# VectorE's subtraction of the turned head sums, moved into the following place behind that place's maxima

## The edit

`turn_low` is taken out of VectorE's list of extras at its own place j, and is issued one place later, j + 1, behind `maxima(n, j + 1)` and ahead of `low(n, j)`. So the subtraction of turn 1 goes from place 0 to place 1, and that of turn 0 from place 2 to place 3, in each of the 15 passes. The instruction, its wait, its semaphore and the programs of the other engines are the same. The two turns after the last pass are not touched.

```diff
                     if n < LAST:
                         maxima(n, j)
+                    for slot, kind, k in misc_of(n):
+                        if kind == "turn" and slot == j - 1:
+                            turn_low(1 if r == 1 else 0, k, TURNS[n] + 2 - k, misc_index(n, kind, k))
                     if j and n < LAST:
                         low(n, j - 1)
                     elif n and j == 0:
...
                         if kind == "xmax":
                             activation_scale(misc_index(n, kind, k))
-                        if kind == "turn":
-                            turn_low(1 if r == 1 else 0, k, TURNS[n] + 2 - k, misc_index(n, kind, k))
                         if kind == "out":
```

## The computation

```python
kv_c = xn @ W_kv_down                       # 64 latents per token
k    = concat(kv_c @ W_k_nope, rope(kv_c @ W_k_rope))   # 4 key heads
v    = kv_c @ W_v
q    = concat(q_c @ W_q_nope, rope(q_c @ W_q_rope))     # 16 query heads, q_c = xn @ W_q_down
attn = softmax(mask(q @ k.T * scale))       # causal, 1024 x 1024 per head
out  = (attn @ v) @ W_o
```

## The kernel as it stood

| what | value |
|---|---|
| executions | 709.28, 708.5, 709.09 us; median 709.09 us |
| profiled execution: span | 704.9 us; its own whole time is not given apart. The median is 4.2 us above the span |
| TensorE matmul busy | 622.8 us (88%) |
| VectorE busy | 534.4 us (76%) |
| GpSimd busy | 477.0 us (68%) |
| ScalarE busy | 460.4 us (65%) |
| packets of the DMA queue of SyncE | 79.6% of 16 engines' span |
| passes 0 to 31 | from about 90 us to about 641 us of the span |

### Profiler output for the unedited kernel

The page is one execution under the profiler, slowest core; times in us unless marked ns, Lnnn a source line. Parts: engine busy times, 40 slices in busy tenths (PEclk is TensorE's granted clock), DMA queues, the critical chain, the costliest instruction groups (busy, mean ns, idle before and its releaser), DMA issues.

```text
span 704.9 us, 15757 instructions
## 1 busy us (share of the span) xinstructions
PE 622.8 (88%) x6279; PEld 486.1 (69%) x6282; DVE 534.4 (76%) x822; ACT 460.4 (65%) x715; POOL 477.0 (68%) x256
## 2 busy tenths in 40 slices
PE   7989888768989989998998998999899989985956
PEld 5666566557867678776876786778678867774635
DVE  6734889965667968786877777878778777875896
ACT  3465755666766757675768767767687677764754
POOL 2478499955577687768877777877797878710226
PEclk9687999999999999999999999999999999997979
DMA  9773975688898998999989998999799879796003
GB/s 260 255 236 125 225 153 95 109 156 169 206 165 150 159 166 162 147 163 186 181 137 157 156 149 150 165 178 168 131 165 157 151 132 162 134 153 106 9 1 119
DMA packets 323607, 108.32 MB, mean 154 GB/s; under 512 B 305808, under 2 KB 314576, under 8 KB 323408
## 3 DMA queue, kind: packets, MB, share of 16 engines
q1 hardware_dynamic: 322752, 106.74, 79.6%
q10 hardware_dynamic: 784, 0.59, 0.3%
HBM read 21.30 MB, written 10.49 MB: 45 GB/s over the span
## 4 chain that ended last, share of the span: by engine, by line
PE 40%; DVE 27%; ACT 11%; issue 10%; DMA 6%; POOL 5%; SPq 1%; POOLq 0%; DVEq 0%; ACTq 0%
PE psum L1066 37%; DVE small L869 10%; DVE p_src L877 6%; ACT psum L685 5%; DMA pt<-p_src 4%; ACT p_src L679 2%; DMA acc<-in_L_attn_x 2%; DVE o_lo L901 2%; DVE hid L1046 1%; ACT o_hi L667 1%; DVE small L1015 1%; POOL res L540 1%; DVE acc L768 1%; DVE acc L907 1%; PE psum L1267 1%
## 5 line engine op out<-in xcount | busy, mean ns | idle before, releaser
L679 ACT ACTIVATE p_src<-psum,small 128x1024 f16<-128x1024 f32 (+7 forms) x256 | 183.3, 742 | 177.9 <-DVE small L869 177.8
L869 DVE TENSOR_REDUCE small<-psum 128x1 f32<-128x1024 f32 (+7 forms) x256 | 186.3, 748 | 35.0 <-PE psum L1066 34.6
L877 DVE TENSOR_TENSOR p_src<-psum,p_src 128x1024 f16<-128x1024 f32 (+2 forms) x192 | 182.3, 949 | 33.0 <-ACT psum L685 32.5
L685 ACT ACTIVATE psum<-psum,small 128x1024 f32<-128x1024 f32 (+7 forms) x256 | 178.0, 718 | 0.0
L1066 PE MATMUL psum<-k_hi,q_hi 128*128 128x512 f32 (+2 forms) x384 | 159.2, 415 | 20.5 <-DVE p_src L877 10.1
L1066 PE MATMUL psum<-kv_tok,pt 128*128 128x65 f16 (+1 forms) x3456 | 144.3, 197 | 30.6 <-DVE p_src L877 16.7
L1066 PEld LDWEIGHTS psum<-kv_tok,pt 128*128 128x128 f16 x3456 | 121.4, 99 | 71.0 <-issue 35.3
L473 POOL TENSOR_TENSOR q_swap<-q_raw,sin_sb 32x1024 f32<-32x1024 f32 x32 | 75.8, 2370 | 97.7 <-ACT q_raw L613 97.1
L1066 PE MATMUL psum<-k_hi,q_lo 128*128 128x512 f32 (+2 forms) x384 | 133.8, 348 | 0.0
L1066 PE MATMUL psum<-k_lo,q_hi 128*128 128x512 f32 (+2 forms) x384 | 133.3, 347 | 0.0
L1066 PEld LDWEIGHTS psum<-k_hi,q_hi 128*128 128x128 f32 x384 | 75.6, 197 | 29.3 <-issue 12.7
(11 more groups left out here) (160 smaller groups left out, 924.4 us busy)
## 6 DMA issues: line engine op xcount, KB each, us to landing
pt<-p_src SPq DMA_TRANSPOSE x288, 3.5
wq_split<-w_split SPq DMA_DIRECT2D x4, 1024.0 KB, 5.0
k_rotated<-k_split SPq DMA_DIRECT2D x8, 512.0 KB, 3.4
wq<-wq_split SPq DMA_DIRECT2D x16, 256.0 KB, 4.0
acc<-in_L_attn_x SPq DMA_DIRECT2D x4, 512.0 KB, 7.7
ffn_t<-in_L_attn_W_o SPq DMA_DIRECT2D x1, 2048.0 KB, 19.4
k_hi<-k_rotated SPq DMA_DIRECT2D x8, 256.0 KB, 4.4
k_lo<-k_rotated SPq DMA_DIRECT2D x8, 256.0 KB, 4.9
```

The costliest lines, as they stand in the source:

```text
L679: ins = act.activation(p_src[u][:, 0, at:at + w], psum[:, COLS[i]:COLS[i] + w], ACT.Exp, bias=nb)
L685: ins = act.activation(ps, ps, ACT.Exp, bias=nb)
L869: dve.tensor_reduce(sm["mcol"][:, NT * (n % 2) + i:NT * (n % 2) + i + 1], psum[:, COLS[i]:COLS[i] + (i + 1) * P], AX.X, ALU.max, negate=True)\
L877: dve.tensor_tensor(p_src[u][:, 1, :], psum[:, o:o + WIDE[u]], p_src[u][:, 0, :], ALU.subtract)\
```

## Forecast, written ahead of the run

The prediction took TensorE as the bound, reached by VectorE's stalls for ScalarE's copy mainly in r = 3 passes. Terms 9.6 + 4.8 + 3.6 + 0.5 = 18.5 us, off 709.1, gave 690.6 us; range 686 to 700.

## On the chip

| kernel | executions | median |
|---|---|---|
| changed | 692.73, 687.88, 692.3, 691.28 us | 691.79 us |
| before, same chip | 4, from 708.5 to 711.04 us | 709.18 us |

The account below looks back on a forecast made before the run.

Parts of the forecast that it names:

- Pass 19: Pass with r = 3: earlier maxima cut TensorE's waits for small weights, 2.4 us; with passes 15, 23, 27, 9.6 us.
- Passes 7 and 11: VectorE reaches the keys' last step earlier, so GpSimd starts the next query earlier: 1.8 us each, 3.6 us (bounds 1.5, 4.4).
- Pass 3: Same chain as pass 19 up to TensorE's wait at tile 0's values: 2.4 us, estimated between 1.4 and 3.0.
- Pass 31: Same chain as pass 19 up to TensorE's 3.01 us wait at tile 0's values: 2.4 us, an estimate.
- the r = 1 passes: Seven passes: VectorE gets ahead, but TensorE gives back only fractions after pass 29: 0.5 us (bounds 0 and 2).
- rival A: Transposes land too late for the earlier readers: 1.3 us lost in six passes, 698.4 us; chance 0.19.
- the share as a ceiling: DMA share 0.92 in pass 19 taken as a full resource: pass shortened to 16.0 us only, whole time 696.6 us.
- B: Pass 19: the wait only changes its name, VectorE standing at maxima 3 for scores 3; 709 us, chance 0.05.
- C: Passes with r = 1: subtraction comes behind the wait for scores, `low` 2 0.61 us late; 713.4 us, chance 0.03.
- D: VectorE's lead also ends what is left of TensorE's 27.9 us outside the first passes: 23 us gain, 686 us; chance 0.05.

Follow-up runs that it names:

- Experiments 1: Kernel before with only one turn's subtraction moved one place later: turn 0 alone 693.76 us (ratio 0.9768), turn 1 alone 703.51 us (0.9929).
- experiment 2: Kernel before with both subtractions moved in one kind of pass only: r = 3 alone 692.61 us (ratio 0.9765), r = 1 alone ratio 0.9954.
- the second: Profile of the changed kernel run once more, unaltered, on another chip: 687.67 us, ratio 0.9700 to the kernel before.
- the third: Profile of the changed kernel run again, unaltered, beside the kernel with two repairs: 690.74 us, ratio 0.9743 to the kernel before.
- experiment 6: Changed kernel with the later groups' low keys subtracted by VectorE instead of GpSimd: 685.87 us, ratio 0.9645 to the kernel before.
- experiment 5: Kernel before, VectorE's order old, with only the second batch row's keys stored and loaded earlier in SyncE's queue: 707.67 us, ratio 0.9980.
- Experiment 4: Changed kernel with the second batch row's first keys stored and loaded earlier in SyncE's queue: 685.57 us, ratio 0.9643 to the kernel before.
- experiments 3: Changed kernel with the subtractions put behind the following place's small weights instead of ahead of them: 692.09 us, ratio 0.9724 to the kernel before.
- both repairs: Changed kernel with the second batch row's keys loaded earlier and later low keys subtracted by VectorE: 683.13 us, ratio 0.9644 to the kernel before.

## Looking back

### Why the prediction was right, and where it was not

**Pass 19, step by step: right.** With 3.83 us added, the trace of the changed kernel has maxima 1 at 427.51 (forecast 427.55), turn 1's subtraction at 429.07 (429.07), `low` 0 at 429.67 (429.68), maxima 3 at 433.19 (433.3), turn 0's subtraction at 434.40 (434.5), `low` 2 at 435.00 (435.1), `low` 3 at 436.94 (437.0) and scores 0 of pass 20 at 438.31 (438.25). The pass gave 2.34 of the 2.4 us, and the three like it the same to 0.02 us, 9.35 us for a term of 9.6. Experiments 1 and 2 show that it is the subtractions of r = 3, and mostly turn 0's.

**Passes 7 and 11: the mechanism right, its size too low, and a loss behind it that I did not have.** The pairs gave 1.74 and 1.29 us in the profile, 1.35 and 1.45 in the second, 2.59 and 1.65 in the third, for 1.8 each. That GpSimd's chain behind the keys sets this was said; experiment 6 shows it. Counted from the start of pass 7, GpSimd's key step starts 2.24 us earlier (17.47 instead of 19.71), where I had 1.8, and the wait for `q_lo` ends 2.21 to 2.22 us earlier in all three profiles. TensorE comes to it 1.9 us earlier, where I had 0.8, so the wait shrinks only from 2.89 to 2.56. What is missing to 2.2 was lost behind the wait: the granted clock fell after it, in the kernel before too, but there a little later, from the second set of scores on (249.70), in the changed kernel from the second product on (248.91).

**Pass 3: this term failed.** I had taken 2.4 us, on the ground that its chain up to the wait is that of pass 19. That VectorE's order held pass 3 up is right, as experiment 5 shows, but not the size: once nothing else is late it is 3.55 us, above even my upper bound of 3.0, in part because TensorE also stood for `low` 0 there (0.85 us in experiment 5) and not for `low` 2 alone. And the profile gave 0.40 in pass 3 and 0.55 with pass 4, less than my lower bound of 1.4. The step that was missing is what is late next: the row of before with 2.41 us ahead of the first scores of pass 4 was TensorE waiting for keys, whose load stands in SyncE's queue behind transposes. When VectorE's stalls went, this wait grew to 4.86 us, which takes back 2.45 of the 3.55, and TensorE's busy time in pass 3 grew by 0.54 at the lower granted clock (0.87 for 0.96). Experiment 4 took the wait away, and passes 3 and 4 became 7.25 us shorter.

**Pass 31 and the r = 1 passes.** 2.10 us from pass 31 on for a term of 2.4. For r = 1 I had 0.5 us: the last of them gave 1.25, the five middle pairs 0.40 together, and passes 5 and 6 lost 1.87 in the profiled execution. That was pass 6, 20.42 us where 18.66 stood before: TensorE waited 2.71 us in it for a transpose, 1.57 before, and the granted clock was 0.92 behind. It is rival A's mechanism in one place. In the two other profiles pass 6 took 18.87 and 18.94 us, and the old order of VectorE shows the same loss in experiment 5 (20.12), so it goes with the execution and is not shown to be the change's. The five middle pairs vary as much: 0.40 us here, 1.93 in the second profile.

**The sum.** 9.35 + 1.74 + 1.29 + 0.55 + 2.10 + 1.25 + 0.40 - 1.87 = 14.8 us; with what lies ahead of pass 3 (0.62 later) and smaller passes it is the 14.1 of the spans. Without pass 6's loss it is near 16. The medians show 17.4, 3.3 more than the spans: the profiled execution of before was some 2.3 us under its median (an estimate), and that of the changed kernel 0.9 above its own. Against the one profile of before the three of the changed kernel give 14.1, 20.0 and 13.0 us; they start pass 3 at 133.19, 129.67 and 136.28. So the total came closer to the forecast than the terms did: pass 3's missing 2 us were partly made up by pass 29, and the rest is the variation between executions. That it came within 1.2 us is in part luck.

**The rivals.** A (transposes land late) did not happen as a whole: 9.1 us of waits against 8.6, with the longest one in pass 6 (2.71 us, where 1.57 stood before), and passes of 15.07 us with a DMA share of 1.03, where the share as a ceiling would have given 16.0. B (the wait changes its name) is right in kind, since VectorE now waits for scores 3, but for 0.71 us only, and pass 19 is not at 17.4. C (slower, through r = 1) is refuted by experiment 2: moving those alone gives 0.9954. D (larger) did not happen either; 12.2 of the 27.9 us are left, which is what the forecast left.

### What to carry to other kernels

When an engine in the middle of a chain stands for a result that nobody needs soon, put the work that others wait for ahead of the stalled instruction, and go only as far as its buffer allows: one place here gave 17 us, a second one for half of the instructions took 15 of them back. Where a gain is carried from one pass to a similar one, read in that pass which wait comes last after the stall is gone, queues of DMA issues included. A wait put down to "issue" ahead of the first use of an input can be the input's load: add its time from issue to landing to its issue, and compare. And read a difference between two profiles with care, since each is one execution.

### What the runs showed of the hardware

**The granted clock can fall behind a wait of TensorE, and such a wait then costs more than itself.** The first scores of pass 4 behind the wait of 4.86 us took 0.76 us, where the same matmul took 0.47 without that wait; the windows say that of the two levels, 1.2 and 2.4 GHz, the lower one was granted for a part of passes 3 and 4. The kernel before has it too: behind its 2.41 us the first product still took 0.47 us, and the one 0.83 us later 0.78. The windows of passes 3 and 4 in the kernel before, in the changed kernel, and in that with the keys earlier:

```profile
132.57:156.05 23.48, 16.77 (x158) 12.60 (x159) 16.41 (x24) 14.91 (x23) 16.11 (x8) 0.96 0.84 158
156.05:177.10 21.05, 19.25 (x196) 15.97 (x194) 12.09 (x19) 13.76 (x23) 12.57 (x6) 0.88 0.74 142
```

```profile
133.19:156.27 23.08, 17.31 (x178) 13.42 (x175) 16.67 (x24) 14.79 (x23) 19.77 (x9) 0.87 0.88 160
156.27:177.17 20.90, 18.89 (x196) 15.28 (x194) 12.09 (x18) 13.41 (x23) 8.70 (x5) 0.90 0.82 143
```

```profile
131.60:148.93 17.33, 16.32 (x196) 13.13 (x193) 16.64 (x24) 13.12 (x21) 14.17 (x7) 1.00 0.91 167
148.93:168.62 19.69, 16.67 (x178) 13.27 (x175) 12.09 (x20) 15.00 (x26) 13.62 (x7) 1.00 1.06 174
```

The wait was 4.86 us, and without it the two passes are 6.96 us shorter (43.98 to 37.02): TensorE is also busy 3.2 us less in them (36.20 to 32.99, 374 instructions in both) at a granted clock of 1.00 for 0.87 and 0.90. The length of the wait alone doesn't decide it. In pass 23 of experiment 5 the clock fell (0.87) with waits of 1.76 and 0.75 us, and the same pass of the kernel before, with 1.76 and 1.04, kept 1.00; so did pass 13 with both repairs behind 2.45 us. What decides is not shown.

**The middle passes of the changed order repeat to 0.02 us.** The middle passes with r = 3 took 15.06 to 15.08 us in all three profiles of the changed kernel and in those of experiments 3, 4, 6 and both repairs. So such a pass, read from one profile, is a far finer measure than whole executions, which spread over 5 to 9 us for the changed kernel. It holds only for passes at a granted clock of 1.00 and with no long wait: passes 19 and 23 of experiment 5 took 17.62 and 18.66 us, where the kernel before has 17.41 and 17.40.
